# A fourth buffer of gathered rows in phase A, and x of four groups gathered first

## Chip, core and metric

The kernel runs on one core of a Trainium2 chip. The metric is the device time of one execution in microseconds (us), lower is better. The engines of the core run beside each other, each with its own instruction queue: TensorE (PE), VectorE (DVE), ScalarE (ACT), GpSimd (POOL) and SyncE (SP). They wait for each other through semaphores that are written out by hand. SP and ACT issue the plain DMAs; POOL issues all indirect ones (a gather or scatter of 128 rows by a column of 128 indices).

## What is computed

Two layers of a graph network on 100,000 nodes of 64 features and 25,000 edges, each with a residual and a layer norm. From the reference, shortened:

```python
# layer 0, with row, col = src, dst
Wh = h @ W + b
sim = sum(Wh[row] * Wh[col]) / maximum(norm(Wh[row]) * norm(Wh[col]), EPS)
base = adj_v * softplus(deg_coeff[0] * deg_v + deg_coeff[1]) * (row != col)
prop_pos = segment_sum((base * relu(sim))[:, None] * Wh[col], row)     # prop_neg with -relu(-sim)
out0 = scale * (coeff[0] * prop_pos + coeff[1] * prop_neg + coeff[2] * Wh)
x = layernorm(x + out0)
# layer 1
h = silu(concat([x[row], x[col], edge_feat]) @ We1.T + be1)
m_ij = silu(h @ We2.T + be2)
agg = segment_sum(m_ij, row)
x = layernorm(x + silu(concat([x, agg]) @ Wn1.T + bn1) @ Wn2.T + bn2)
```

## The kernel before

**Edges and nodes.** The 25,000 edges are T = 196 tiles of 128 (with padding), in 49 groups of G = 4 tiles. The 100,000 nodes are 98 dense chunks of 1,024 rows. A node without edges needs only the dense part (layer 0 and layer 1 without sums), which is done for all nodes; the rows of nodes that have edges are then overwritten by scatters.

**Set-up.** DVE sorts the edges by source on the chip. Meanwhile POOL gathers x of the destinations in edge order, 196 gathers (`dst_i`), in 14 pieces that SP writes to `edge_rows` in memory together with edge features, edge factor and destination: one record per edge. DVE then makes the weights and the constant rows: `left` holds a row for each kind, and `rows8` its bf16 parts in three partitions (0, 32, 64), made by three casts with a subtraction between (L1070 to L1081). PE adds such a row to a whole bank of sums by one bf16 matmul (`rows_in_psum`, L539). Kind ROW_C is filled, but no matmul names it.

**Phase A** (`body_a`, layer 0 and the first half of what follows). For group i POOL gathers x of the sources (4 gathers, `xg[..., ROW:]` from `src_at`) and the records of its edges in sorted order (4 gathers, `xg[..., 0:ROW]` from `edge_rows` by `edge_at`). PE transposes them (L606), ACT copies edge and destination out of the buffer (L826, L827, semaphore `a_edge`); then the buffer is free. DVE ends with the group's sums in `sm` (L1284, semaphore `a_sum`), which POOL scatters to `prop_sums` (4 scatters, L460). Each body also does one or two of the dense chunks; the first 24 steps of the dense work (`early_steps`) stand before group 0 on PE, ACT and DVE.

**Phase B** (`body_b`, layer 1). For each group, last first, POOL gathers the sums of the destinations by `dst_at` (4 gathers) to `pg`, and scatters the finished rows to the output (4 scatters, L464). `pg` has four buffers: the three of `xg` and `zd0`, a buffer of the dense work.

**The order on POOL** is written out in its queue, and POOL does one thing after another. In phase A, iteration i gathers group i and scatters group i-6. Group i waits until PE and ACT have taken group i-3 out of its buffer (`a_xt_ps`, `a_edge`: count i-2). In iteration 0, x of groups 0 to 2 is gathered first, then POOL waits until all records are in memory (`piece_out`), then the records of group 0 are gathered; iterations 1 and 2 gather only records. The scatter of group n waits for `a_sum` n+1:

```python
            for i in range(GROUPS + 6):
                q = i % 3
                if i < GROUPS:
                    wait(pool, a_xt_ps, i - 2)
                    wait(pool, a_edge, i - 2)
...
                n = i - 6
                if n >= 0:
                    wait(pool, a_sum, n + 1)
```

Between the phases POOL waits for the last `a_edge`, for all scatters to have landed (`a_acc`), and for `x1d_set`, after which `zd0` is free.

Of the kernel before, what the change touches and what calls it, by code (L numbers as in the profile page):

```python
# [5 lines left out]
I32 = mybir.dt.int32  # L6
BF16 = mybir.dt.bfloat16
# [24 lines left out]
def wait(eng, sem, value):  # L32

    if isinstance(value, int) and value <= 0:
        return
    eng.wait_ge(sem, value)
    eng.nop(nofuse=True)
# [33 lines left out]
def gnn(nc, x, src, dst, edge_attr, edge_w, edge_w2, W, b, deg_coeff, coeff_param, scale_param,  # L71
        We1, be1, We2, be2, Wn1, bn1, Wn2, bn2, out):
    N, F = x.shape
    E, EF = edge_attr.shape
    P = 128
    T = -(-E // P)
    G = 4
# [5 lines left out]
    R = 8  # L83
    CH = P * R
    CHUNKS = -(-N // CH)
# [31 lines left out]
    with ctx:  # L117
        def sb(name, shape, dt=F32):
            return ctx.enter_context(nc.sbuf_tensor(name, shape, dt))
# [4 lines left out]
        def sem(name):  # L124
            return ctx.enter_context(nc.semaphore(name))
# [21 lines left out]
        bn2_c = sb("bn2_c", [P, F])  # L147

        PARTS = (0, 32, 64)
        ROW_Z, ROW_N2, ROW_WH, ROW_C = range(4)  # L150
        ones_b = sb("ones_b", [65, P], BF16)
        rows8 = sb("rows8", [65, 4, R, F], BF16)
        part_b = sb("part_b", [P, 4, F], BF16)
        part = sb("part", [P, 4, F])
        left = sb("left", [P, 4, F])
        rmean = sb("rmean", [P, 3])
        be1_col = sb("be1_col", [P, 1])
        be2_col = sb("be2_col", [F, 1])
# [42 lines left out]
        AT += 3 * C  # L201
        assert AT <= T * 2 * F

        xg = [sb(f"xg{q}", [P, G, ROW + F]) for q in range(3)]
        xt = [sb(f"xt{q}", [P, G * P]) for q in range(2)]
        wh = sb("wh", [P, G, 2 * F])
        wd = [sb(f"wd{q}", [P, G, F]) for q in range(2)]
# [33 lines left out]
        efg = vd[0][:, 0:P]  # L241
        eft = vd[1][:, 0:P]
        sqo = sqv[:, 0:G * F]
        pg = [a[:, :, 0:F] for a in xg] + [zd[0][:, 0:G * F].rearrange("p (g f) -> p g f", g=G)]
        res = [a[:, :, :] for a in sm]

        p_t, p_x, p_w, p_z, p_s, p_d, p_e, p_o = (ps(n) for n in
# [21 lines left out]
        vd_set = sem("vd_set"); sqv_set = sem("sqv_set"); var2_set = sem("var2_set")  # L269
        od_set = sem("od_set"); od_out = sem("od_out")  # L270

        a_edge = sem("a_edge"); a_xg = [sem(f"a_xg{k}") for k in range(3)]
        a_xt_ps = sem("a_xt_ps"); a_xt = sem("a_xt"); a_wh_ps = sem("a_wh_ps"); a_wh = sem("a_wh")
        a_y = sem("a_y"); a_dot = sem("a_dot"); a_n2 = sem("a_n2")
        a_link = sem("a_link"); a_msg = sem("a_msg"); a_msg_ps = sem("a_msg_ps"); a_links = sem("a_links")
# [22 lines left out]
        def grp(i):  # L298
            return bass.ds(i * G, G)
# [139 lines left out]
        @block.gpsimd  # L439
        def _(pool):  # L440
            ch = Chain(pool, pool_chain)
            nc.gpsimd.memset(dst_i[96:P, :], 0).then_inc(dst_pad, 1)
            pool.wait_ge(dst_pad, 1)
            nc.gpsimd.iota(edge_no[:, :], pattern=[[1, T]], base=0, channel_multiplier=T)
            nc.gpsimd.iota(lane[:, :], pattern=[[0, 1]], base=0, channel_multiplier=1).then_inc(consts_set, 1)
            pool.wait_ge(consts_set, 1)
            ch.step(nc.gpsimd.memset(ew[96:P, :], 0.0))
            nc.gpsimd.memset(ew2[96:P, :], 0.0).then_inc(pads_set, 1)
            pool.wait_ge(pads_set, 1)
            ch.step(nc.gpsimd.memset(ident[:, :], 0.0))  # L450
            nc.gpsimd.affine_select(out=ident[:, :], in_=ident[:, :], compare_op=ALU.not_equal, fill=1.0,
                                    base=0, pattern=[[-1, P]], channel_multiplier=1).then_inc(consts_set, 1)
            pool.wait_ge(consts_set, 2)

            def gather(to, table, index, done):
                nc.gpsimd.indirect_dma_start(to, None, table, bass.IndirectOffsetOnAxis(ap=index, axis=0))\  # L456
                    .then_inc(done, 16)

            def scatter(table, index, of, done):
                nc.gpsimd.indirect_dma_start(table, bass.IndirectOffsetOnAxis(ap=index, axis=0), of, None)\  # L460
                    .then_inc(done, 16)

            def scatter_some(table, index, of, done):
                nc.gpsimd.indirect_dma_start(table, bass.IndirectOffsetOnAxis(ap=index, axis=0), of, None,  # L464
                                             bounds_check=N - 1, oob_is_err=False).then_inc(done, 16)

            def tiles(i):
                return range(i * G, (i + 1) * G)


            pool.wait_ge(dst_in, 48)
            for n in range(ROUNDS):
                k = n % RING
                wait(pool, piece_out[k], 16 * (n // RING))
                for j in range(PIECE):
                    gather(row_ring[k][:, j, META:ROW], x, dst_i[:, n * PIECE + j:n * PIECE + j + 1], piece_x[k])

            pool.wait_ge(at_set, 1)
            for i in range(GROUPS + 6):
                q = i % 3  # L480
                if i < GROUPS:
                    wait(pool, a_xt_ps, i - 2)
                    wait(pool, a_edge, i - 2)
                    for n in range(i, i + 3 if i == 0 else i if i < 3 else i + 1):
                        for j, t in enumerate(tiles(n)):
                            gather(xg[n % 3][:, j, ROW:ROW + F], x, src_at[:, t:t + 1], a_xg[n % 3])
                    if i == 0:
                        for k in range(RING):
                            pool.wait_ge(piece_out[k], 16 * len(range(k, ROUNDS, RING)))
                    for j, t in enumerate(tiles(i)):  # L490
                        gather(xg[q][:, j, 0:ROW], meta, edge_at[:, t:t + 1], a_xg[q])
                if i == 5:
                    pool.wait_ge(sums_zero, 16 * GROUPS)
                    pool.wait_ge(flags_set, 1)
# [3 lines that stand above are left out]
                    for j, t in enumerate(tiles(n)):  # L498
                        scatter(sums_all, sum_at[:, t:t + 1], sm[n % 4][:, j, :], a_acc[n % 4])
            pool.wait_ge(a_edge, GROUPS)  # L500
            for k in range(4):
                pool.wait_ge(a_acc[k], 16 * G * len(range(k, GROUPS, 4)))

            pool.wait_ge(x1d_set, CHUNKS)
            for i in range(GROUPS + 7):
                if i < GROUPS:
                    wait(pool, b_v, i - 3)
                    for j, t in enumerate(tiles(GROUPS - 1 - i)):
                        gather(pg[i % 4][:, j, :], sums, dst_at[:, t:t + 1], b_pg[i % 4])
                if i == 4:  # L510
                    pool.wait_ge(od_out, 16 * CHUNKS)
                n = i - 7
                if n >= 0:
                    wait(pool, b_out, n + 1)
                    for j, t in enumerate(tiles(GROUPS - 1 - n)):
                        scatter_some(out, out_at[:, t:t + 1], res[n % 4][:, j, :], b_sct[n % 4])
            for k in range(4):
                pool.wait_ge(b_sct[k], 16 * G * len(range(k, GROUPS, 4)))

        @block.tensor  # L520
        def _(pe):
# [76 lines left out]
            def body_a(i, r, h, k):  # L598
                q = r % 2
                steps = STEPS[i]  # L600
                if live(i):
                    wait(pe, a_xg[i % 3], (i // 3 + 1) * (32 * G))
                    wait(pe, a_xt, i)
                    wait(pe, hd_set, chunk_no(k, steps[0], 3))
                    for j in range(G):
                        last_mm = tr(p_t[:, j * P:(j + 1) * P], xg[i % 3][:, j, META:META + 2 * F], ident[:, :])  # L606
                    last_mm.then_inc(a_xt_ps, 1)
                wait(pe, a_y, least(i, GROUPS))
                dense_z(k, steps[0])
# [104 lines left out]
        def _(act):  # L714
# [103 lines left out]
            def body_a(i, r, h, k):  # L818
                q = r % 2
                steps = STEPS[i]  # L820
                if live(i):
                    wait(act, a_xt_ps, i + 1)
                    wait(act, a_wh_ps, i * 2)
                    nc.scalar.copy(xt[0][:, :], p_t[:, :]).then_inc(a_xt, 1)
                    wait(act, a_xg[i % 3], (i // 3 + 1) * (32 * G))
                    nc.scalar.copy(edge[:, grp(i), :], xg[i % 3][:, :, 0:EF + 1])  # L826
                    nc.scalar.copy(dst_at[:, grp(i)], xg[i % 3][:, :, EF + 1].bitcast(I32)).then_inc(a_edge, 1)  # L827
                dense_sq(k, steps[0])
                dense_x1t(k, steps[0])
                if live(i - 1):  # L830
# [90 lines left out]
        def _(dve):  # L921
# [144 lines left out]
            ch.mark(V.tensor_copy(z_w[0:F, 0:F], w2z[0:F, :]))  # L1066
            ch.mark(V.tensor_copy(z_w[F:P, F:P], w2z[F:P, :]))

            for kind, of in ((ROW_Z, zrow), (ROW_N2, bn2_c), (ROW_WH, brow), (ROW_C, brow_c)):
                t = ch.mark(V.tensor_copy(left[:, kind, :], of[:, :]))  # L1070
            ch.need(t)
            for k, p0 in enumerate(PARTS):
                rows_ins = V.tensor_copy(rows8[p0:p0 + 1, :, :, :],
                                         left[p0:p0 + 1, :, :].unsqueeze(2).to_broadcast([1, 4, R, F]))
                if k < 2:
                    ch.mark(rows_ins)
                    ch.step(V.tensor_copy(part_b[:, :, :], left[:, :, :]))
                    ch.step(V.tensor_copy(part[:, :, :], part_b[:, :, :]))
                    ch.step(TT(left[:, :, :], left[:, :, :], part[:, :, :], ALU.subtract))
                else:  # L1080
                    rows_ins.then_inc(weights_set, 1)  # L1081
# [295 lines left out]
```

## Time and profile before

| | |
|---|---|
| device time, median of 3 runs | 1517.75 us (1517.45 to 1519.02) |
| the profiled execution: time, span | 1518.03 us, 1516.1 us |
| granted TensorE clock, mean | 0.929 |
| POOL busy | 1140.4 us (75% of the span) |
| DVE busy | 1098.6 us (72%) |
| PE busy | 1043.3 us (69%) |
| ACT busy | 724.9 us (48%) |

Times in the rows are in us from the start of the span; ns where it is said. A row of the timeline names the start, the duration, the engine, the line, the operation, what is written and read, and in brackets how long the engine was idle before it and what ended that. "issue" means that it waited for nothing that the profile shows. A buffer that shares memory with another is shown by the first name: the ring of records is `y_all`. Buffer numbers are left out.

### The profile page before, as it was taken

The numbers are of one execution on the slowest core, as the hardware profiler recorded it, in microseconds if no ns is written. First come the engines' busy times: TensorE is split into PE (matmuls) and PEld (weight loads), VectorE is DVE, ScalarE is ACT, GpSimd is POOL, SyncE is SP. The second block draws the span as 40 slices with busy tenths as digits, with TensorE's granted clock in tenths as the row PEclk, the third lists the DMA queues.
The fourth block names the chain that finished last, engine by engine and source line by source line (L and its number), as shares of the span: only waits on it lengthen the run. The fifth ranks groups of instructions, "written<-read, shape, count | busy, mean of one in ns | idle before, by whom it ended". The sixth has DMA issues, their size and how long they took to land. (4 is left out here: it accounts for less than half of the span.)

```text
span 1516.1 us, 30329 instructions
## 1 busy us (share of the span) xinstructions
PE 1043.3 (69%) x6217; PEld 787.2 (52%) x6217; DVE 1098.6 (72%) x3674; ACT 724.9 (48%) x1527; POOL 1140.4 (75%) x1187
## 2 busy tenths in 40 slices
PE   0114666788888887887787878637777777877773
PEld 0103545666676666666666766524444444544541
DVE  7676666787878887887777787737777777666662
ACT  4002454565565666655564555314445554344441
POOL 7777777667777777777777777777777777777776
PEclk9999999999999999999999899759999999888786
DMA  8984444333333333333333333221111111111110
GB/s 177 386 330 157 140 147 154 102 102 100 104 99 101 106 104 100 100 105 90 102 103 89 96 99 86 73 53 40 39 39 38 38 41 38 35 38 39 34 27 21
DMA packets 130383, 146.69 MB, mean 97 GB/s; under 512 B 77396, under 2 KB 80097, under 8 KB 130118
## 3 DMA queue, kind: packets, MB, share of 16 engines
q1 hardware_dynamic: 78128, 77.98, 16.7%
q0 software_dynamic: 37632, 41.31, 12.5%
q10 hardware_dynamic: 14486, 25.90, 4.6%
q8 instruction: 47, 0.77, 0.2%
q14 instruction: 90, 0.74, 0.2%
HBM read 65.11 MB, written 80.48 MB: 96 GB/s over the span
## 5 line engine op out<-in xcount | busy, mean ns | idle before, releaser
L464 POOL DMA_INDIRECT out_dram<-sm,out_at x196 | 195.7, 999 | 59.7 <-issue 58.8
L456 POOL DMA_INDIRECT xg<-in_x_dram,src_at x196 | 187.6, 957 | 67.0 <-issue 57.6
L460 POOL DMA_INDIRECT prop_sums<-sm,sum_at x196 | 191.7, 978 | 59.7 <-issue 58.5
L456 POOL DMA_INDIRECT y_all<-in_x_dram,dst_i x196 | 189.5, 967 | 60.9 <-issue 59.4
L456 POOL DMA_INDIRECT xg<-edge_rows,edge_at x196 | 185.1, 944 | 59.7 <-issue 58.5
L581 PE MATMUL p_t<-x1t,wt 128*128 128x512 f32 x196 | 108.4, 635 | 101.3 <-ACT x1t L782 101.3
L456 POOL DMA_INDIRECT xg<-prop_sums,dst_at x148 | 142.8, 965 | 46.7 <-issue 46.1
L672 PE MATMUL p_w<-xt,wt 128*128 128x512 f32 x98 | 73.0, 836 | 86.7 <-ACT xt L911 86.7
L773 ACT ACTIVATE sqd<-p_e 128x512 f32<-128x512 f32 x98 | 58.6, 598 | 145.1 <-PE p_e L547 109.5
L547 PEld LDWEIGHTS p_o<-n_w,hd 128*128 128x128 f32 x784 | 111.0, 205 | 4.5
L547 PEld LDWEIGHTS p_e<-z_w,xdt 128*128 128x128 f32 x784 | 110.1, 203 | 4.2
L547 PE MATMUL p_o<-n_w,hd 128*128 128x128 f32 x784 | 111.0, 288 | 0.0
L547 PE MATMUL p_e<-z_w,xdt 128*128 128x128 f32 x784 | 110.0, 286 | 0.0
L789 ACT ACTIVATE hd<-p_t,bn_col 128x512 f32<-128x512 f32 x98 | 67.3, 687 | 80.2 <-PE p_t L581 80.0
L1271 DVE TENSOR_TENSOR_SCAN run<-links,run,p_x 64x512 f32<-64x512 f32 x48 | 61.0, 1272 | 58.8 <-ACT links L855 58.8
L893 ACT ACTIVATE sq<-wh 128x512 f32<-128x512 f32 x49 | 30.9, 630 | 130.4 <-DVE wh L1347 130.4
L581 PEld LDWEIGHTS p_t<-x1t,wt 128*128 128x128 f32 x196 | 29.4, 190 | 122.0 <-issue 122.0
L885 ACT ACTIVATE x1d<-p_w,be_col 128x512 f32<-128x512 f32 x49 | 33.7, 687 | 115.9 <-PE p_w L674 115.9
L674 PEld LDWEIGHTS p_w<-vd,wt 128*128 128x128 f32 x392 | 70.1, 252 | 35.3 <-issue 35.3
L1163 DVE TENSOR_TENSOR vd<-p_o,x1d 128x512 f32<-128x512 f32 x98 | 67.8, 692 | 16.6 <-PE p_o L547 16.0
L1175 DVE TENSOR_REDUCE raw<-sqv 128x8 f32<-128x512 f32 x98 | 66.6, 679 | 16.4 <-ACT sqv L796 16.4
L1150 DVE TENSOR_TENSOR x1d<-zd,p_z 128x512 f32<-128x512 f32 x98 | 67.4, 688 | 14.5 <-DVE p_z L1134 11.5
(240 smaller groups left out, 2983.1 us busy)
## 6 DMA issues: line engine op xcount, KB each, us to landing
prop_sums<-y_all SPq DMA_DIRECT2D x49, 512.0 KB, 6.4
xd<-in_x_dram SPq DMA_DIRECT2D x98, 256.0 KB
out_dram<-od ACTq DMA_DIRECT2D x98, 256.0 KB
edge_rows<-y_all SPq DMA_DIRECT2D x14, 686.0 KB, 4.3
prop_sorted<-sm SPq DMA_DIRECT2D x49, 128.0 KB
xd<-prop_sorted SPq DMA_DIRECT2D x25, 128.0 KB, 2.2
y_all<-in_x_dram,dst_i POOLq DMA_INDIRECT x196, 3.5
xg<-in_x_dram,src_at POOLq DMA_INDIRECT x196
```

What stands on the lines that cost most here:

```text
L456: nc.gpsimd.indirect_dma_start(to, None, table, bass.IndirectOffsetOnAxis(ap=index, axis=0))\
L460: nc.gpsimd.indirect_dma_start(table, bass.IndirectOffsetOnAxis(ap=index, axis=0), of, None)\
L464: nc.gpsimd.indirect_dma_start(table, bass.IndirectOffsetOnAxis(ap=index, axis=0), of, None, bounds_check=N - 1, oob_is_err=False).then_in ...
L547: last_mm = mm(p[:, s], left[:, s], right, start=False, stop=k == 3)
L581: mm(p_t[:, :], wt[:, 7, :], x1t[:, :], start=True, stop=True).then_inc(hd_ps, 1)
L672: mm(p_w[:, :], wt[:, 0, :], xt[q][:, :], start=True, stop=False)
L674: last_mm = mm(p_w[:, j * P:(j + 1) * P], wt[:, 1 + j, :], eft, start=False, stop=j == G - 1)
L789: A(hd[:, :], p_t[:, :], ACT.Silu, bias=bn1_col[:, :]).then_inc(hd_set, 1)
L1150: TT(r8(x1d[(EARLY + c) % 2]), r8(zd[(EARLY + c) % 2]), bc(roots_at[:, V1], F), ALU.mult).then_inc(x1d_set, 1)
L1163: TT(vd[(EARLY + c) % 2][:, :], p_o[:, :], x1d[(EARLY + c) % 2][:, :], ALU.add).then_inc(vd_set, 1)
L1175: V.tensor_reduce(raw[:, V2], r8(sqv), AXX, ALU.add).then_inc(var2_set, 1)
L1271: TTS(run[1 - q][:, :], links[:, :], p_x[0:F, :], 0.0 if isinstance(i, int) and i == 1 else run[q][:, G * P - 1:G * P], ALU.mult, ALU.add)\
```

## The change

There are four buffers `xg` in place of three. The space comes from the constant rows: kind ROW_C goes, so `rows8`, `part_b`, `part` and `left` hold 3 kinds in place of 4. All indices and waits of `xg` go by four: group i waits for group i-4, and in iteration 0 x of groups 0 to 3 is gathered first, before the records of group 0. In phase B `pg` is the four `xg`, without `zd0`, and the wait for `x1d_set` goes.

```diff
-        ROW_Z, ROW_N2, ROW_WH, ROW_C = range(4)
+        ROW_Z, ROW_N2, ROW_WH = range(3)
         ones_b = sb("ones_b", [65, P], BF16)
-        rows8 = sb("rows8", [65, 4, R, F], BF16)
-        part_b = sb("part_b", [P, 4, F], BF16)
-        part = sb("part", [P, 4, F])
-        left = sb("left", [P, 4, F])
+        rows8 = sb("rows8", [65, 3, R, F], BF16)
+        part_b = sb("part_b", [P, 3, F], BF16)
+        part = sb("part", [P, 3, F])
+        left = sb("left", [P, 3, F])
...
-        xg = [sb(f"xg{q}", [P, G, ROW + F]) for q in range(3)]
+        xg = [sb(f"xg{q}", [P, G, ROW + F]) for q in range(4)]
...
-        pg = [a[:, :, 0:F] for a in xg] + [zd[0][:, 0:G * F].rearrange("p (g f) -> p g f", g=G)]
+        pg = [a[:, :, 0:F] for a in xg]
...
             for i in range(GROUPS + 6):
-                q = i % 3
+                q = i % 4
                 if i < GROUPS:
-                    wait(pool, a_xt_ps, i - 2)
-                    wait(pool, a_edge, i - 2)
-                    for n in range(i, i + 3 if i == 0 else i if i < 3 else i + 1):
+                    wait(pool, a_xt_ps, i - 3)
+                    wait(pool, a_edge, i - 3)
+                    for n in range(i, i + 4 if i == 0 else i if i < 4 else i + 1):
                         for j, t in enumerate(tiles(n)):
-                            gather(xg[n % 3][:, j, ROW:ROW + F], x, src_at[:, t:t + 1], a_xg[n % 3])
+                            gather(xg[n % 4][:, j, ROW:ROW + F], x, src_at[:, t:t + 1], a_xg[n % 4])
...
-            pool.wait_ge(x1d_set, CHUNKS)
             for i in range(GROUPS + 7):
...
-                    wait(pe, a_xg[i % 3], (i // 3 + 1) * (32 * G))
+                    wait(pe, a_xg[r], (k + 1) * (32 * G))
...
-            for kind, of in ((ROW_Z, zrow), (ROW_N2, bn2_c), (ROW_WH, brow), (ROW_C, brow_c)):
+            for kind, of in ((ROW_Z, zrow), (ROW_N2, bn2_c), (ROW_WH, brow)):
                 t = ch.mark(V.tensor_copy(left[:, kind, :], of[:, :]))
             ch.need(t)
             for k, p0 in enumerate(PARTS):
                 rows_ins = V.tensor_copy(rows8[p0:p0 + 1, :, :, :],
-                                         left[p0:p0 + 1, :, :].unsqueeze(2).to_broadcast([1, 4, R, F]))
+                                         left[p0:p0 + 1, :, :].unsqueeze(2).to_broadcast([1, 3, R, F]))
```

On POOL at the start of phase A, after the 196 gathers of destinations, the order changes so (- before, + the change; an x gather is `in_x_dram,src_at`, a record gather `edge_rows,edge_at`, and each row carries its count or what it waits for):

```order
 L456 DMA y_all<-in_x_dram,dst_i 128x64 x13
 L456 DMA xg<-in_x_dram,src_at 128x64 [waits at_set]
-L456 DMA xg<-in_x_dram,src_at 128x64 x11
+L456 DMA xg<-in_x_dram,src_at 128x64 x15
 L456 DMA xg<-edge_rows,edge_at 128x98 [waits piece_out5,piece_out4,piece_out6,piece_out3,piece_out7,piece_out2,piece_out8,piece_out1,piece_out0]
-L456 DMA xg<-edge_rows,edge_at 128x98 x11
-L456 DMA xg<-in_x_dram,src_at 128x64 [waits a_xt_ps,a_edge]
-L456 DMA xg<-in_x_dram,src_at 128x64 x3
-L456 DMA xg<-edge_rows,edge_at 128x98 x4
+L456 DMA xg<-edge_rows,edge_at 128x98 x15
 L456 DMA xg<-in_x_dram,src_at 128x64 [waits a_xt_ps,a_edge]
 L456 DMA xg<-in_x_dram,src_at 128x64 x3
```

The four x gathers of group 3 move in front of the records of group 0, and its four record gathers follow those of group 2 without a wait; the first iteration with a wait is that of group 4.

On DVE in the set-up, the part that makes the constant rows, before:

```order
L1070 COPY left<-brow 128x64
L1070 COPY left<-brow_c 128x64
L1073 CAST rows<-left 1x2048
L1077 CAST part_b<-left 128x256
L1078 CAST part<-part_b 128x256
L1079 TENSOR_TENSOR left<-left,part 128x256
L1073 CAST rows<-left 1x2048
```

and in the change (its lines are one less):

```order
L1069 COPY left<-brow 128x64
L1072 CAST rows<-left 1x1536
L1076 CAST part_b<-left 128x192
L1077 CAST part<-part_b 128x192
L1078 TENSOR_TENSOR left<-left,part 128x192
L1072 CAST rows<-left 1x1536
```

One copy is gone, and the casts are a quarter shorter; the third cast follows in the same way.

## Rows read from the trace of the kernel before

**Rows 1.** Windows: POOL from its first gather to its last scatter.

```profile
core 0: us, POOL busy (x), PEclk, DMA share, GB/s
4.40:1509.90 1505.50, 1138.52 (x1176) 0.93 0.34 97
```

**Rows 2.** Waits of POOL over the span: us in total, times, longest.

```profile
POOL xg L456 <- issue: 162.2, 527, 2.0
...
POOL xg L456 <- ACT dst_at L827: 10.0, 9, 3.2
```

**Rows 3.** Timeline of POOL at the start of phase A.

```profile
253.63 0.94 POOL L456 DMA_INDIRECT xg<-in_x_dram,src_at  x1 [0.30 <-issue]
...
272.36 0.94 POOL L456 DMA_INDIRECT xg<-edge_rows,edge_at  x1 [0.30 <-issue]
...
286.53 0.94 POOL L456 DMA_INDIRECT xg<-in_x_dram,src_at  x1 [3.24 <-ACT dst_at L827]
...
309.20 0.94 POOL L456 DMA_INDIRECT xg<-in_x_dram,src_at  x1 [3.00 <-ACT dst_at L827]
...
334.95 0.98 POOL L456 DMA_INDIRECT xg<-in_x_dram,src_at  x1 [0.94 <-ACT dst_at L827]
...
351.12 0.99 POOL L456 DMA_INDIRECT xg<-in_x_dram,src_at  x1 [1.28 <-ACT dst_at L827]
...
361.17 1.00 POOL L460 DMA_INDIRECT prop_sums<-sm,sum_at  x1 [0.30 <-issue]
```

**Rows 4.** Timeline of POOL at the end of phase A.

```profile
994.21 0.97 POOL L460 DMA_INDIRECT prop_sums<-sm,sum_at  x1 [0.30 <-issue]
...
1006.05 0.98 POOL L456 DMA_INDIRECT xg<-prop_sums,dst_at  x1 [1.96 <-issue]
```

**Rows 5.** Timeline of ACT: the copies that free groups 0, 2 and 4.

```profile
285.55 0.20 ACT L827 COPY dst_at<-xg 128x4 int32<-128x4 int32 x1
...
308.22 0.20 ACT L827 COPY dst_at<-xg 128x4 int32<-128x4 int32 x1
...
333.94 0.21 ACT L827 COPY dst_at<-xg 128x4 int32<-128x4 int32 x1
```

**Rows 6.** Timeline of PE: the transposes of group 0.

```profile
284.08 0.60 PE L606 MATMUL p_t<-ident,xg 128*128 128x128 f32 x4
```

**Rows 7.** Waits of PE, 280 to 690 us, then 690 to 1000 us.

```profile
PE p_t L606 <- DMA xg<-edge_rows,edge_at: 1.0, 1, 1.0
...
PE p_t L606 <- DMA xg<-edge_rows,edge_at: 22.3, 7, 4.6
```

**Rows 8.** Timeline of DVE: the sums of groups 0 and 2.

```profile
318.79 0.41 DVE L1284 TENSOR_TENSOR sm<-p_s,last 128x256 f32<-128x256 f32 x1
...
350.98 0.41 DVE L1284 TENSOR_TENSOR sm<-p_s,last 128x256 f32<-128x256 f32 x1
```

**Rows 9.** Part 6 of the page: median us from issue to landing, last.

```profile
y_all<-in_x_dram,dst_i POOLq DMA_INDIRECT x196, 3.5
```

**Rows 10.** Timeline of DVE: the sums of group 47.

```profile
992.99 0.39 DVE L1284 TENSOR_TENSOR sm<-p_s,last 128x256 f32<-128x256 f32 x1
```

**Rows 11.** Timeline of DVE: the constant rows in the set-up.

```profile
117.23 0.91 DVE L1046 MEMSET rows<- 65x1024 uint32 x1
...
122.72 1.35 DVE L1073 CAST rows<-left 1x2048 bf16<-1x2048 f32 x1
...
126.55 0.29 DVE L1077 CAST part_b<-left 128x256 bf16<-128x256 f32 x1
...
128.08 1.22 DVE L1073 CAST rows<-left 1x2048 bf16<-1x2048 f32 x1
```

**Rows 12.** Timeline of POOL beside these casts.

```profile
123.34 1.75 POOL L456 DMA_INDIRECT y_all<-in_x_dram,dst_i  x1 [0.30 <-issue]
125.40 1.94 POOL L456 DMA_INDIRECT y_all<-in_x_dram,dst_i  x1 [0.30 <-issue]
127.64 1.79 POOL L456 DMA_INDIRECT y_all<-in_x_dram,dst_i  x1 [0.30 <-issue]
```

More of the change, by code:

```diff
@@ L270, in gnn @@
         od_set = sem("od_set"); od_out = sem("od_out")
-        a_edge = sem("a_edge"); a_xg = [sem(f"a_xg{k}") for k in range(3)]
+        a_edge = sem("a_edge"); a_xg = [sem(f"a_xg{k}") for k in range(4)]
         a_xt_ps = sem("a_xt_ps"); a_xt = sem("a_xt"); a_wh_ps = sem("a_wh_ps"); a_wh = sem("a_wh")
@@ L605, in body_a @@
                     for j in range(G):
-                        last_mm = tr(p_t[:, j * P:(j + 1) * P], xg[i % 3][:, j, META:META + 2 * F], ident[:, :])
+                        last_mm = tr(p_t[:, j * P:(j + 1) * P], xg[r][:, j, META:META + 2 * F], ident[:, :])
                     last_mm.then_inc(a_xt_ps, 1)
@@ L824, in body_a @@
                     nc.scalar.copy(xt[0][:, :], p_t[:, :]).then_inc(a_xt, 1)
-                    wait(act, a_xg[i % 3], (i // 3 + 1) * (32 * G))
-                    nc.scalar.copy(edge[:, grp(i), :], xg[i % 3][:, :, 0:EF + 1])
-                    nc.scalar.copy(dst_at[:, grp(i)], xg[i % 3][:, :, EF + 1].bitcast(I32)).then_inc(a_edge, 1)
+                    wait(act, a_xg[r], (k + 1) * (32 * G))
+                    nc.scalar.copy(edge[:, grp(i), :], xg[r][:, :, 0:EF + 1])
+                    nc.scalar.copy(dst_at[:, grp(i)], xg[r][:, :, EF + 1].bitcast(I32)).then_inc(a_edge, 1)
                 dense_sq(k, steps[0])
```

## Prediction

> **What bounds the kernel now.** I read first how much of the span GpSimd (POOL) spends on its indirect DMAs. Between 4.4 and 1509.9 us it issues 1,176 of them, busy 1138.52 us, 0.968 us each [rows 1]; the other 367 us are gaps. Second, the waits of POOL: nearly all gaps are put down to "issue", and each is the same 0.30 us that stands in front of any indirect DMA in the timeline [rows 2, 3]. 1,175 gaps of 0.30 to 0.31 us are about 358 us, so only some 9 us of the kernel are time in which POOL really waited. POOL is the bound from its first gather to its last scatter: whatever it waits less, the kernel ends earlier, as long as nothing it waits for later is late. An engine that gets faster elsewhere gives nothing.
>
> Third, where those 9 us lie. The row "xg <- ACT dst_at" [rows 2] has 9 waits, 10.0 us. In the timeline of POOL they stand at the beginning of phase A, in front of the x gathers of groups 3, 5, 7 and 8: gaps of 3.24, 3.00, 0.94 and 1.28 us [rows 3]. Less the 0.30 us that is always there: 2.94 + 2.70 + 0.64 + 0.98 = 7.26 us. The rest is the 1.96 us gap at 1006.05 between the phases [rows 4], 1.66 us over the usual.
>
> Why does POOL wait there? Group i may be gathered only when ACT has copied edge and dst of group i-3 (three buffers). ACT's copy of group 0 ends at 285.75, of group 2 at 308.42, of group 4 at 334.15 [rows 5]. PE and ACT are busy with the 24 early dense chunks until then: PE transposes group 0 at 284.08 with no wait for gathered rows [rows 6], though those rows were issued by 273.30 [rows 3]. The other engines start late but go faster than POOL: PE waits 1.0 us for gathered rows before 690 us and 22.3 us after it [rows 7]. So they catch up, and from about 690 us they follow POOL's gathers.
>
> **The change, step by step.**
>
> *One more group ahead.* POOL's order becomes 16 x gathers, 16 record gathers, then group 4. At 1.25 us each from 253.63 [rows 3] these 32 end at 293.6. Group 4 needs group 0's copy (285.75): there already. Group 5 comes at 303.6 and needs group 1; group 6 at 313.6 and needs group 2 (308.42): 5.2 us to spare. Group 8 comes at 351.12 - 7.26 = 343.9 and needs group 4 (334.15). None of the four waits is left: -7.26 us.
>
> *What is late next.* POOL reaches the scatters earlier, and they wait for DVE's sm. The first scatter stands 16 gathers after 309.20, at 329.2; it comes 5.64 us earlier, at 323.5, and its sm is written by 319.20 [rows 3, 8]. The scatter of group 2 comes at 361.17 - 7.26 = 353.91 [rows 3]; its sm is written by 351.39 [rows 8]. 2.5 us is the least to spare of the scatters that I worked out; behind a waiting scatter stand all further gathers, so a wait here would cost its full length. The old schedule of DVE holds, since the engines take group 0 no later: its last record gather moves from 272.36 to 277.35, the landing of a gather is 3.5 us after issue [rows 9], 280.9, and PE comes at 284.08, 3.2 us later. With that cover gone each us of lateness would first eat the 2.5 us.
>
> *Does the lead last?* The engines are not touched by the lead until they catch up, which now happens some groups later, because POOL is about 8 us further ahead. In the last stretch they follow the gathers as before, so the last sums move with POOL. Least to spare there: the scatter of group 47 at 994.21 with its sm written by 993.38 [rows 4, 10], 0.83 us, both moved alike.
>
> *Constant rows, 3 kinds for 4.* DVE's set-up loses one copy (0.10 us of step), and three casts of 2048 elements, 1.35, 1.22 and 1.22 us, become 1536 [rows 11]. Cast time by element from 0.29 us for 256 and 1.22 us for 2048 is 0.52 ns; 512 fewer save 0.27 us, three times 0.8 us. The memset of 0.91 us [rows 11] loses a quarter, 0.2 us, and the small casts and subtractions between lose some hundredths each. That DVE finishes some 1.4 us earlier starts the dense work earlier; this is worth nothing by itself, but gives the scatters that much more cover.
>
> POOL, however, gains directly. Three of its gathers lie on these casts and took 1.75, 1.94 and 1.79 us in place of 0.94 [rows 12]: 2.66 us lost on the engine that is the bound. The bounds are therefore 0 (it is not the casts' length that counts) and 2.66 us (nothing of it left). The third gather ended 0.13 us after the cast that it met; if a stalled gather ends with its cast, each loses 0.27 us: 0.8 us. The first cast also starts 0.3 us earlier against the gathers, of which I count 0.3 us. I take 1.1 us.
>
> The trace has a gather that began first, at 127.64, with the cast at 128.08, and was still held until the cast was over. The Trainium skill (SBUF — State Buffer, "SBUF: two separate sides") says that the one of the two that starts first gets the shared port pair for its whole instruction. By the rule the third gather would not have been held and two would profit, 0.54 us in place of 0.8, and the sum would be 0.3 us smaller; the row speaks against it.
>
> *The transition.* The wait for x1d_set falls away. It had long been met; the 1.66 us are the landing of the last scatters, which the gathers still need. Nothing. The buffer of every fourth group's sums becomes xg3 in place of zd0: same DMAs and bytes, nothing.
>
> Sum: 7.26 + 1.1 = 8.4 us. The profiled execution has 1518.03 us with a span of 1516.1; the median of the three runs is 1517.75. Span 1516.1 - 8.4 = 1507.7; time 1517.75 - 8.4 = **1509.4 us**.
>
> **Rivals.**
>
> 1. *A part is given back at the scatters.* If DVE's sums of groups 0 to 8 come 3 to 6 us later than now, because of the records of group 0 or because the engines meet more traffic, the scatters wait up to 3.5 us of it: 1511 to 1513.5 us. For it: only 2.5 us of cover. Against it: the set-up gives 1.4 us more, and PE did not wait for rows in this stretch.
>
> 2. *Not faster.* The other engines set the end of phase A. If they did not catch up, the last sums would come at their old times, and of the lead only the 0.83 us at group 47's scatter would be left: 1516.9 us. Against it: the 22.3 us in which PE waited for gathered rows after 690 us; a lead of 8.4 us is less than that.
>
> 3. *Slower.* The four x gathers put 5.0 us in front of group 0's records. If those landed much later than a gather does now, all of phase A would start late. No gain is left when PE gets them 2.5 + 8.4 = 10.9 us after 284.08, at 295; from 298 on the kernel is slower by over 0.2%; with 299, 1521.9 us. They are issued by 278.3, so it takes a landing of over 16 us against 3.5. Its time: 1521.9 us and more.
>
> 4. *The gathers on the casts.* 0 or 2.66 in place of 1.1: 1510.5 or 1507.8 us. This is the likeliest case's own range.
>
> **Chances and range.** The forecast with rival 4's range: 0.78. Rival 1: 0.13. Rival 2: 0.06. Rival 3: 0.03. 0.2% of the time is 3.0 us, about what a measurement of this kernel can tell from no change. Faster: 0.78 and rival 1 with 0.12, 0.90; same: rival 2 and what is left of rival 1, 0.07; slower 0.03. The likeliest case's own range is 1507.8 to 1510.5. The range reaches into rival 1: 1507.6 to 1512.0.
>
> **What the profile of the changed kernel would show.** POOL's waits: no gap over 0.35 us in front of an x gather; the row for ACT dst_at under 1 us in place of 10.0. Group 4's x gathers begin at about 292.5, the first scatter at 322.5, phase B at 997.7, all without a long gap. PE's transposes of group 0 at 282 to 283 without a wait for rows. The three casts at 0.95 us and the gathers beside them 1.5 us over the usual in total. PE's waits for gathered rows in phase A smaller by about the lead. I am wrong if a scatter to prop_sums shows a wait for DVE sm over 0.35 us (rival 1, or 2 if it is in the last groups), or if PE's first transposes wait for rows (rival 3).

## The result, and the profile after

The changed kernel takes 1509.25 us (median of 3 runs, 1509.04 to 1509.44) against 1517.75: ratio 0.9942, 95% interval 0.9919 to 0.9964, 8.5 us faster. The profiled execution has a span of 1507.1 us (before 1516.1). Its granted TensorE clock is 0.938 against 0.929.

POOL's waits on ACT in phase A are gone. In their place stands a smaller wait, for DVE's sums (waits of POOL over the span; before, [rows 2] had 10.0 us on ACT). These totals count the 0.30 us that stands before every indirect DMA; "over the usual" below means without it.

```profile
POOL xg L456 <- issue: 177.5, 577, 1.9
...
POOL prop_sums L460 <- DVE sm L1283: 2.8, 6, 1.3
...
POOL xg L456 <- ACT dst_at L826: 0.6, 2, 0.3
```

The timeline of POOL shows where; its rows answer to [rows 3, 4]:

```profile
251.26 0.94 POOL L456 DMA_INDIRECT xg<-in_x_dram,src_at  x1 [0.30 <-issue]
...
291.25 0.94 POOL L456 DMA_INDIRECT xg<-in_x_dram,src_at  x1 [0.30 <-issue]
...
321.23 1.00 POOL L460 DMA_INDIRECT prop_sums<-sm,sum_at  x1 [0.30 <-issue]
...
336.73 0.99 POOL L460 DMA_INDIRECT prop_sums<-sm,sum_at  x1 [0.62 <-issue]
...
352.88 0.99 POOL L460 DMA_INDIRECT prop_sums<-sm,sum_at  x1 [1.26 <-DVE sm L1283]
...
997.63 0.98 POOL L456 DMA_INDIRECT xg<-prop_sums,dst_at  x1 [1.94 <-issue]
```

Read it against the kernel before. POOL reaches phase A 2.37 us earlier (251.26 for 253.63). Group 4's x (291.25) starts without a gap. The scatters of groups 1 and 2 wait 0.32 and 0.96 us over the usual 0.30: a new wait of 1.28 us. The row that names "issue" for the 0.62 us is the same wait: DVE wrote the sums of group 1 from 335.54 to 335.95, and the scatter began 0.78 us after that, as the scatter of group 2 began 0.79 us after its sums:

```profile
351.69 0.40 DVE L1283 TENSOR_TENSOR sm<-p_s,last 128x256 f32<-128x256 f32 x1
```

Phase B begins 8.42 us earlier (997.63 for 1006.05). The sum: 0.2 us that the first gather came earlier, 2.1 us less lost on gathers in the set-up, 7.26 us of waits gone, 1.28 us of new ones: 8.3 us. The last 0.6 us of the span's 9.0 came in phase B, mostly from POOL's DMAs there (383.6 us in sum for 384.3).

The set-up is what I had wrong in the sum. DVE's casts of the constant rows (the rows of [rows 11]):

```profile
123.00 1.74 DVE L1072 CAST rows<-left 1x1536 bf16<-1x1536 f32 x1
...
125.84 1.74 DVE L1072 CAST rows<-left 1x1536 bf16<-1x1536 f32 x1
...
128.87 1.75 DVE L1072 CAST rows<-left 1x1536 bf16<-1x1536 f32 x1
```

A quarter fewer elements, and 1.74 us in place of 1.22 (1.35 for the first). And POOL beside them (the rows of [rows 12]):

```profile
124.32 1.41 POOL L456 DMA_INDIRECT y_all<-in_x_dram,dst_i  x1 [0.30 <-issue]
126.03 0.94 POOL L456 DMA_INDIRECT y_all<-in_x_dram,dst_i  x1 [0.31 <-issue]
127.28 0.94 POOL L456 DMA_INDIRECT y_all<-in_x_dram,dst_i  x1 [0.30 <-issue]
128.53 1.06 POOL L456 DMA_INDIRECT y_all<-in_x_dram,dst_i  x1 [0.30 <-issue]
```

Before, three gathers lost 2.66 us; now 0.6 us is lost. The slow cast leaves POOL alone: the gather at 126.03 lay wholly inside the second cast and took 0.94 us. The one that took 1.41 us ran on past the end of the first cast, over the small casts behind it. In five of the experiments with slow casts a gather took 1.71 us there and 0.9 us was lost in all. The other side of the slow cast: DVE finishes the weights 1.4 us later, and PE takes group 0 at 284.63 in place of 284.08.

PE still catches up: after 690 us it waits 13.5 us for gathered rows (22.3 in [rows 7]).

```profile
PE p_t L605 <- DMA xg<-edge_rows,edge_at: 13.5, 6, 4.5
```

### The profile page after: what moved, and what is told of

Its sections match the earlier page's. It is cut to its first block and busy times, and to the rows that moved or that the text cites. A ratio compares the mean times of both kernels' runs of the same rounds, so it can differ in the third digit from the quotient of the medians.

```text
span 1507.1 us, 30325 instructions
## 1 busy us (share of the span) xinstructions
PE 1033.8 (69%) x6217; PEld 776.4 (52%) x6217; DVE 1100.3 (73%) x3673; ACT 726.8 (48%) x1527; POOL 1137.5 (75%) x1187
## 5 line engine op out<-in xcount | busy, mean ns | idle before, releaser
L456 POOL DMA_INDIRECT xg<-prop_sums,dst_at x196 | 188.6, 962 | 61.4 <-issue 60.7
L671 PE MATMUL p_w<-xt,wt 128*128 128x512 f32 x98 | 63.2, 732 | 80.4 <-ACT xt L910 80.4
L673 PEld LDWEIGHTS p_w<-vd,wt 128*128 128x128 f32 x392 | 62.2, 226 | 29.2 <-issue 29.2
```

What stands on the lines that cost most here:

```text
L671: mm(p_w[:, :], wt[:, 0, :], xt[q][:, :], start=True, stop=False)
L673: last_mm = mm(p_w[:, j * P:(j + 1) * P], wt[:, 1 + j, :], eft, start=False, stop=j == G - 1)
```

## The experiments

Eleven kernels, in three sets; each set has its own runs of the kernel before (medians 1518.22, 1518.88 and 1517.34 us), and "faster" is against these. The theory: POOL's queue is the bound, its waits in phase A are set by when the other engines take group 0, and the constant rows act on it only through the casts. The rival: buffers and rows each have a worth of their own that adds up.

**rows_only: three kinds of constant rows, three buffers.** The edit is the part of the diff from `ROW_Z` to `left`, and the casts:

```diff
-        ROW_Z, ROW_N2, ROW_WH, ROW_C = range(4)
+        ROW_Z, ROW_N2, ROW_WH = range(3)
...
-                                         left[p0:p0 + 1, :, :].unsqueeze(2).to_broadcast([1, 4, R, F]))
+                                         left[p0:p0 + 1, :, :].unsqueeze(2).to_broadcast([1, 3, R, F]))
```

> Three kinds of constant rows in place of four, but three buffers xg as before. Theory (POOL's waits are set by when the other engines take group 0): the casts take 1.74 us as in the changed kernel, the gathers beside them lose about 0.6 us in place of 2.66, so POOL comes to phase A about 2.1 us earlier. But it then waits in front of group 3 for ACT's copy of group 0, which comes about 0.6 us later than before. The gap there grows from 3.24 to about 6 us, and the time is that of before or 0.6 us more: 1517.7 to 1518.4. Rival (the terms add up whatever the buffers): 2.1 us faster than before, 1515.6.

Measured: 1519.41 us, ratio 1.0006 (0.9997 to 1.0014): nothing gained, and above the range that I gave. Its POOL comes to phase A at 251.65, about as in the changed kernel, and then gives the lead back at the four old places:

```profile
285.60 0.95 POOL L456 DMA_INDIRECT xg<-in_x_dram,src_at  x1 [4.28 <-ACT dst_at L827]
...
308.27 0.94 POOL L456 DMA_INDIRECT xg<-in_x_dram,src_at  x1 [2.96 <-ACT dst_at L827]
...
334.03 0.99 POOL L456 DMA_INDIRECT xg<-in_x_dram,src_at  x1 [0.94 <-ACT dst_at L827]
...
351.76 0.99 POOL L456 DMA_INDIRECT xg<-in_x_dram,src_at  x1 [2.85 <-ACT dst_at L827]
```

The four sum to 9.83 us over the usual, 2.57 more than before. The first gap grew less than I wrote, because PE was at group 0 earlier in this execution (283.14); the last one grew instead, to 2.85 us. The terms do not add up; with three buffers the faster set-up is swallowed.

**buf_only: four buffers, four kinds.** The changed kernel with the four kinds put back. The scratch tiles lie in `od`, the output tile of the dense work, which is unused then:

```diff
-        part = sb("part", [P, 3, F])
-        left = sb("left", [P, 3, F])
...
         od = sb("od", [P, R * F])
+        left, part = (od[:, 4 * F * k:4 * F * (k + 1)].rearrange("p (k f) -> p k f", k=4) for k in range(2))
```

> Four buffers xg, but four kinds of constant rows as before (the two scratch tiles left and part lie in the dense output tile od, which is unused then). Theory: casts at 1.2 to 1.35 us and about 2.7 us lost on the gathers, as before; all four waits on ACT in phase A gone, and no wait for sums in front of the first scatters, since the engines are as early as before: 7.3 us faster than before, 1510.4, about 1.1 us slower than the changed kernel. Rival (the new wait at the scatters belongs to the fourth buffer, whatever the set-up does): 6 us faster, 1511.7, with about 1.3 us of waits for sm in front of the scatters of groups 1 and 2.

Measured: 1510.54 us, ratio 0.9944 (0.9931 to 0.9957), 7.7 us faster than its runs of before. The casts are back at 1.35 us for the first, and the gathers lose as before:

```profile
122.31 1.35 DVE L1071 CAST rows<-od 1x2048 bf16<-1x2048 f32 x1
```

```profile
122.92 1.76 POOL L455 DMA_INDIRECT y_all<-in_x_dram,dst_i  x1 [0.31 <-issue]
124.98 1.94 POOL L455 DMA_INDIRECT y_all<-in_x_dram,dst_i  x1 [0.30 <-issue]
127.23 1.78 POOL L455 DMA_INDIRECT y_all<-in_x_dram,dst_i  x1 [0.30 <-issue]
```

Between there and phase B POOL's timeline has no gap over 0.34 us. Phase B begins at 998.97, 7.08 us earlier than before. The four waits are worth their 7.3 us, and the fourth buffer alone does not bring the new wait at the scatters; here PE was at group 0 at 282.71.

**even_cast: the changed kernel, the repeats outermost in the cast.**

```diff
-                rows_ins = V.tensor_copy(rows8[p0:p0 + 1, :, :, :],
-                                         left[p0:p0 + 1, :, :].unsqueeze(2).to_broadcast([1, 3, R, F]))
+                rows_ins = V.tensor_copy(rows8[p0:p0 + 1, :, :, :].rearrange("a k r f -> a r k f"),
+                                         left[p0:p0 + 1, :, :].unsqueeze(1).to_broadcast([1, R, 3, F]))
```

> The changed kernel with the three casts written with the 8 repeats outermost in place of the 3 kinds: same elements, same result. Theory (the casts lost their fast form because the outermost dimension of what is read is 3): 0.95 us each in place of 1.74, and gathers beside them held again, 1 to 2 us in all; the engines come to group 0 about 2.4 us earlier, so the 1.3 us of waits at the scatters go. Sum against the changed kernel between -0.8 and +0.2 us: 1508.5 to 1509.5. Rival (the casts are slow because of where the tiles now lie, or for another reason): 1.74 us still, 1509.25.

Measured: 1509.98 us, ratio 0.9942 (0.993 to 0.9953). The time is a little over the range. The mechanism is shown: the same elements of the same tiles at 0.95 us, and three gathers held again (DVE, then POOL):

```profile
123.02 0.95 DVE L1072 CAST rows<-left 1x1536 bf16<-1x1536 f32 x1
```

```profile
123.09 1.86 POOL L456 DMA_INDIRECT y_all<-in_x_dram,dst_i  x1 [0.30 <-issue]
125.26 1.58 POOL L456 DMA_INDIRECT y_all<-in_x_dram,dst_i  x1 [0.30 <-issue]
127.14 1.41 POOL L456 DMA_INDIRECT y_all<-in_x_dram,dst_i  x1 [0.30 <-issue]
```

2.03 us over 0.94 each. With the same elements in the same tiles, the order of the dimensions decides: 8 outermost is fast, 3 outermost is slow, and 4 was fast in the kernel before. The Trainium skill has this (VectorE: DVE Perf Modes, "What auto-detection actually checks"): the two-port mode wants a single source and a destination in SBUF whose outermost dimensions (leaving out those of size 1) are both even, or equal. The trace agrees if the destination, which has no break, counts as one run of 1536 beside a source of 3 by 8 by 64; taken as 3 by 8 by 64 too, the two would be equal and the cast fast, and it took 1.74 us. No run tried another odd number.

**before_early22: three buffers, earlier engines.**

```diff
-    EARLY = 24
+    EARLY = 22
```

> The kernel before, three buffers, with 22 steps of dense work in front of group 0 in place of 24. Theory (the four waits on ACT come from engines that start late, not from a lack of buffers): group 0 is taken about 8.6 us earlier, when its rows have landed at about 275.5; no wait on ACT is left, 7.3 us faster: 1510.4, the same as a fourth buffer gives by itself. Rival (three buffers are too few whatever the engines do): at least half of the 7.3 us of waits stays, 1513 to 1518.

Measured: 1510.88 us, ratio 0.9944 (0.993 to 0.9957), 8.0 us faster than its runs of before, without a fourth buffer. PE is at group 0 at 274.84 and waits for it:

```profile
274.84 1.09 PE L606 MATMUL p_t<-ident,xg 128*128 128x128 f32 x4 [5.45 <-DMA xg<-edge_rows,edge_at]
```

and POOL's waits on ACT are 1.2 us, four of 0.3. The waits came from engines that take group 0 late; a buffer more, and fewer dense steps in front of group 0, are two cures for one thing.

**rows_only_early22: three buffers, three kinds, 22 early steps.** The two edits above together.

> Three buffers xg as before, three kinds of constant rows, and 22 steps of dense work in front of group 0 in place of 24. Theory: the rows alone gave nothing because POOL waited for group 0 anyway; with group 0 taken early, the 2 us that the slow casts give back to the gathers count beside the 7.3 us of waits: 9.0 us faster than before less what the last scatters wait (0.6 us with 22 steps in the changed kernel), 1509 to 1509.5, level with the changed kernel and 1 to 1.5 us faster than three buffers with 22 steps and the old rows (1510.9). Rival (a fourth buffer is worth something in itself): 1510.5 or more.

Measured: 1508.43 us, ratio 0.9942 (0.9929 to 0.9956), beside 1508.63 for the changed kernel in the same set; a little below the range. It is 8.9 us faster than its runs of before, where before_early22 was 8.0; the intervals of the two overlap, so the medians alone do not settle what the rows add. The profiles show it: phase B begins at 997.39 against 998.50 there, 1.11 us earlier. POOL reaches phase A 1.43 us earlier (251.92 for 253.35) and gives back 0.44 us in two gaps (0.54 us at 327.21, 0.50 us at 342.60) behind ACT's copies. So the rows, worth nothing alone, count once little behind them waits; and beside a group 0 that is taken early the runs show no worth of the fourth buffer.

**early22: the changed kernel with 22 early steps.** The edit of `EARLY` again.

> The changed kernel with 22 steps of dense work in front of group 0 in place of 24; the two go into phase A. Theory: PE, ACT and DVE take group 0 some 6 us earlier, as soon as its rows have landed; the 1.3 us of waits in front of the scatters of groups 1 and 2 go; the other engines still catch up with POOL, since they wait 13.5 us for gathered rows after 690 us: 1508.0. Rival (the engines' slack is too small for two more steps in phase A): waits for sm in front of the last scatters, 1509.3 or more.

Measured: 1509.42 us, ratio 0.9937 (0.9924 to 0.9949): not the 1508.0 expected. The waits at the first scatters are gone, but a new one stands at the sums of group 47:

```profile
985.43 0.97 POOL L460 DMA_INDIRECT prop_sums<-sm,sum_at  x1 [0.87 <-DVE sm L1283]
```

That is 0.57 us, and PE waits only 0.9 us for rows after 690 us: its slack is used up, as the rival had it. The two more steps in phase A are not the whole reason. In rows_only_early22 the same two steps leave PE 10.6 us of such waits. There PE takes group 0 at 273.31; here x of four groups comes first and the records of group 0 land later:

```profile
278.07 1.08 PE L605 MATMUL p_t<-ident,xg 128*128 128x128 f32 x4 [6.64 <-DMA xg<-edge_rows,edge_at]
```

With group 0 taken early, PE is there 3.2 and 4.8 us later than in the two kernels with three buffers (274.84 and 273.31). No run has four buffers, 22 early steps and x of three groups first.

**early23: the changed kernel with 23.** The same line with 23.

> The changed kernel with 23 steps of dense work in front of group 0. With 24 POOL waits 1.3 us for sm at the scatters of groups 1 and 2, with 22 it waits 0.6 us for the last sums. Theory: with 23 the engines are 5 us early enough for the first scatters and have one step less to catch up than with 22: no wait at either place, 0.6 to 1.3 us faster than the changed kernel in the same call. Rival (the two waits are scatter of single executions): no difference from the changed kernel.

Measured: 1508.26 us (1507.84 to 1508.47), ratio 0.9939 (0.9925 to 0.9952). No gap over 0.34 us at any scatter of phase A. Against the changed kernel in the same set it takes 0.4 us less in the median, where 0.6 to 1.3 was expected, and that is within its spread (1507.72 to 1510.98): the waits are gone, the gain is not settled.

**after_again: the changed kernel once more.**

> The changed kernel once more, on the same chip as the two others: 1509.3 within 0.5 us, with 1 to 1.5 us of waits for sm in front of the first scatters.

Measured: 1508.63 us, ratio 0.9944 (0.993 to 0.9957). Its profiled execution, one of the longer ones (1510.71 us), shows the wait for sums at three scatters, larger than in the first profile:

```profile
322.12 0.99 POOL L460 DMA_INDIRECT prop_sums<-sm,sum_at  x1 [0.80 <-DVE sm L1283]
...
338.06 0.99 POOL L460 DMA_INDIRECT prop_sums<-sm,sum_at  x1 [1.05 <-DVE sm L1283]
...
354.21 0.99 POOL L460 DMA_INDIRECT prop_sums<-sm,sum_at  x1 [1.28 <-DVE sm L1283]
```

2.23 us over the usual: in this one PE was at group 0 only at 285.61.

**three_x_first: the changed kernel, x of three groups first.**

```diff
-                    for n in range(i, i + 4 if i == 0 else i if i < 4 else i + 1):
+                    for n in range(i, i + 3 if i == 0 else i if i < 3 else i + 1):
```

> The changed kernel with x of only three groups gathered ahead of the records of group 0; x of group 3 comes in its own iteration, the count of DMAs is the same. Theory (POOL does the same work without a wait, and PE takes group 0 late anyway): the same time as the changed kernel, 1509.25 within 0.3 us. Rival (the order matters, as the records of group 0 come 5 us earlier): waits at the scatters gone, 1508.0; or a wait for the last store of records, now met 5 us earlier, 1510 or more.

Measured: 1509.33 us, ratio 0.9935 (0.9921 to 0.9949). With 24 early steps, and so a PE that is late anyway (284.47), the order of the first gathers does nothing that the runs can tell: group 2's scatter still has a gap of 1.18 us.

**plus4_before and plus4_after: four more gathers ahead of phase A.** They go to a buffer of the sums that is not yet in use, with a semaphore `a_more` of their own.

```diff
+            for j in range(4):
+                gather(sm[3][:, j, :], x, dst_i[:, j:j + 1], a_more)
             pool.wait_ge(at_set, 1)
...
+                if i == 1:
+                    pool.wait_ge(a_more, 64)
```

> The kernel before with four more gathers on POOL just ahead of phase A (5.0 us; their rows are not used). Theory: POOL waits in front of groups 3 to 8 anyway, so the 5.0 us take the place of waits: within 0.5 us of before, 1517.8 to 1518.3, with the four gaps on ACT nearly gone. Rival (POOL is the bound everywhere, each DMA counts): 5.0 us more, 1522.8.

> The changed kernel with the same four more gathers (5.0 us). Theory: only the 1.3 us of waits at the scatters can take them up; 3.7 us more than the changed kernel, 1513.0. Rival (slack is left elsewhere on POOL's queue): under 2 us more, below 1511.3.

Measured: plus4_before 1517.83 us, ratio 0.9992 (0.9983 to 1.0001), no slower than before. Its waits on ACT went from 10.0 to 5.6 us:

```profile
POOL xg L456 <- ACT dst_at L831: 5.6, 10, 2.8
```

I had expected the four gaps nearly gone. Two are, but the one before the x of group 8 is 2.83 us and larger than before. Phase A begins at 258.33, 4.7 us later than before, and phase B at 1006.07, where it was 1006.05.

plus4_after 1514.2 us, ratio 0.9965 (0.9953 to 0.9977), 4.9 us more than three_x_first in the same set (the changed kernel itself is not in it). The same 5.0 us of work are free in one kernel and paid in full in the other. 3.7 were expected. In phase A that holds: its phase B begins at 1001.89, 4.26 us after the changed kernel's, with phase A begun 5.56 us later and no wait left at a scatter. The rest came in phase B, where its first scatter waits 0.58 us longer than the changed kernel's:

```profile
1042.81 1.02 POOL L464 DMA_INDIRECT out_dram<-sm,out_at  x1 [1.01 <-DVE sm L1342]
```

The other half microsecond stands in the lengths of its DMAs in phase B, 384.1 us in sum for 383.6; why they were longer is not known.

## Why the prediction was right, and where it was not

- **POOL is the bound, and only 9 us of it are waits.** Right, and plus4_after shows it on the changed kernel: 5.0 us put into the queue cost 4.9.
- **The four waits go, -7.26 us.** Right: none is in the profile after, and buf_only has this term by itself, 7.7 us in the medians and 7.08 us at the start of phase B.
- **The lead lasts.** Right: phase B begins 8.42 us earlier, and PE waits for rows after 690 us, 8.8 us less than before. Rivals 2 and 3 did not come.
- **"Three casts ... become 1536 ... 512 fewer save 0.27 us."** Wrong in its sign. I took the time by element of the fast form; an outermost dimension of 3 put the casts into the slow one, 1.74 us. The step that failed is this price, and with it "DVE finishes some 1.4 us earlier": it finished 1.4 us later.
- **The gathers on the casts, 1.1 us.** The measured term is 2.1, within the bounds of 0 and 2.66, but by another way than the one I gave: the slow casts do not hold the gathers.
- **No wait at the scatters.** Wrong: 1.28 us came, and the scatter of group 2 showed the sign that I had named for being wrong, a wait for DVE sm over 0.35 us. I had 2.5 us to spare at that scatter, from the end of DVE's write to the scatter's start, and counted 1.4 us more from the set-up. Three things took it. First, a DMA that waits starts 0.78 us after what it waits for has ended, in [rows 3, 5] (285.75 to 286.53) as at both scatters here; of the 2.5 us only 1.7 was to spare. Second, I never took the set-up's gain on POOL off the spare time: without its two waits POOL would have been there at 351.60 (352.88 less 0.96 and 0.32), 2.3 us before my 353.91. Third, DVE's sums came 0.7 us later instead of earlier (352.09 for 351.39). 1.7 - 2.3 - 0.7 is -1.3: the 1.3 us of wait. This is rival 1's mechanism, at a third of its size. The same 0.78 us leaves 0.05 of the 0.83 us that I had at group 47, which is where early22 waits.
- **Rival 1's prices.** Waits of 0.5 to 3.5 us on top of 1509.4 make 1509.9 to 1512.9 us; the 1511 to 1513.5 that I wrote do not follow from them.

So 7.26 + 1.1 = 8.4 was forecast and 7.26 + 2.1 - 1.28 + 0.2 = 8.3 came at the end of phase A. The total is right partly by luck, because two errors of about 1 us cancelled. They are not independent: the form of the cast that frees POOL is the one that makes DVE late, and even_cast, which turns both round, comes out at the same ratio as the changed kernel.

That ACT's copies were late because of the early dense steps is shown by before_early22. The prediction named that cause, and did not draw the conclusion that one number in the code would do as much as the buffer.

## What to carry to other kernels

When one queue is the bound, list its waits over the usual gap and ask what is late at each: more depth and an earlier partner are rival cures, and the second may be a constant. A gain ahead of a wait is worth nothing until the wait is gone, so price edits in the order of the queue, not one by one. When you ask how much time a DMA has to spare behind its partner, take off the delay between the partner's end and the start of a DMA that does wait (0.78 us here). Before you take elements out of a copy, look whether its outermost dimension stays even, and whether a slower form would leave a bound GpSimd in peace.

## What was not expected of the hardware

- A cast of 1536 elements on one partition took 1.74 us as 3 by 8 by 64 and 0.95 us as 8 by 3 by 64; 2048 as 4 by 8 by 64 took 1.22. Gathers of GpSimd that met the fast ones took 1.41 to 1.94 us in place of 0.94, but one that had begun 0.63 us before the cast (in the kernel before, 122.09 and 122.72) took 0.94; one wholly inside a slow one took 0.94, and one that ran on over the small casts behind it took 1.41 or 1.71. In even_cast too a gather that had begun first (127.14) was held by a fast cast (127.48 to 128.43) and ended at 128.55.
- Executions of the kernel before spread over 1515.98 to 1521.75 us in the three sets, those of early23 over 1507.84 to 1508.47 and of buf_only over 1510.21 to 1511.22. The widest spreads are those of kernels in which POOL waits on the other engines at the start of phase A (rows_only 1517.46 to 1521.53), but these also have the most executions, and even_cast and plus4_after, without such waits, spread over 2.1 and 2.4 us.
- In the profiles with 24 early steps PE came to group 0 between 282.7 and 285.6. The granted clock over the early steps is the obvious suspect: the latest, after_again, has 0.95, the kernel before 0.97. But plus4_after, at 0.97 too, came at 285.02, and rows_only, at 0.96, at 283.14 (windows; PE's busy time and count, clock, DMA share, GB/s; before, after_again, plus4_after):

```profile
131.00:284.00 153.00, 104.64 (x618) 0.97 0.46 137
```

```profile
131.00:284.00 153.00, 106.04 (x611) 0.95 0.47 137
```

```profile
131.00:284.00 153.00, 104.24 (x610) 0.97 0.45 137
```

  So the clock does not order these executions by itself. What makes the spread, and whether depth in the queue takes it out, stays open; no run held the clock fixed.
